# ELU stage of a graph network layer: work regrouped from one pair of edge groups per step to two

## The edit

PE now takes two pairs at a time: both transposes of lines, then both transposes of older sums, then both sums on 128x64 tiles. The sums lag one and two pairs, and the transposes of sums three and four. Two pairs of sums share one PSUM bank, and one ACT copy takes both. DVE does two ELUs first, then loads the four bases of two older pairs in one call and without the run-time bounds check, then a one-hot, four additions, and another one-hot. The exponents get six places in place of three, and the lines two in place of three. The diff is cut to the steps of PE, ACT and DVE; the rest adapts POOL and the end of the stage.

```diff
         zi_buf = edge_buf[:, 0:U, :]
-        f_buf = g_buf[:, 0:6, :]
-        m_buf = g_buf[:, 6:12, :]
+        f_buf = g_buf[:, 0:4, :]
+        m_buf = edge_buf[:, 2 * EB + 4:2 * EB + 4 + 2 * PU, :]
...
             turn(TURNS, SHORT)
 
+        def pairs_in(groups):
+
+            return PU if groups == U else SHORT // 2 + 1
+
+        def pair_form(it, q):
+
+            tail = isinstance(it, int) and it == TURNS and q == SHORT // 2
+            return (1, TAIL_ROWS) if tail else (2, P)
...
                 m = it * PU + q
-                f = q % NPS * 2
+                f = q % 2 * 2
...
                 pe.wait_ge(elu_ready, m + 1)
                 pe.wait_ge(hot_ready, m + 1)
-                wait(pe, rows_copied, m)
+                wait(pe, rows_copied, m - q % 2)
                 for k in range(K):
                     for g in range(groups):
-                        last = pe.matmul(ps[g * HALF:(g + 1) * HALF, 4, 0:C], one_hot[0:rows, q % NPS, g, k, :],
-                                         m_buf[0:rows, q % NPS * 2 + g, k * C:(k + 1) * C],
+                        last = pe.matmul(ps[g * HALF:(g + 1) * HALF, 4, q % 2 * C:(q % 2 + 1) * C], one_hot[0:rows, q % NPS, g, k, :],
+                                         m_buf[0:rows, 2 * q + g, k * C:(k + 1) * C],
                                          start=(k == 0), stop=(k == K - 1), tile_position=(0, g * HALF))
                 last.then_inc(win_ready, 1)
...
 
             def turn_c(it, groups):
-                for q in range(groups // 2):
-                    turn_lines(it, q, 2, P)
-                    before, slot = norm(it, q - 2, PU)
-                    if exists(before):
-                        windows(before, slot, 2, P)
-                    before, slot = norm(it, q - 3, PU)
-                    if exists(before):
-                        turn_windows(before, slot, 2)
+                for q in range(0, pairs_in(groups), 2):
+                    turn_lines(it, q, *pair_form(it, q))
+                    turn_lines(it, q + 1, *pair_form(it, q + 1))
+                    for ago in (4, 3):
+                        before, slot = norm(it, q - ago, PU)
+                        if exists(before):
+                            turn_windows(before, slot, 2)
+                    for ago in (2, 1):
+                        before, slot = norm(it, q - ago, PU)
+                        if exists(before):
+                            windows(before, slot, 2, P)
...
                 m = it * PU + q
                 act.wait_ge(lin_turned, m + 1)
-                wait(act, win_ready, m - NPS + 1)
-                f = q % NPS * 2
+                wait(act, win_ready, m - PU + 1)
+                f = 2 * q
                 b = q % 2 * 2
...
-            def copy_rows(it, q, groups):
+            def copy_rows(it, q):
+
                 m = it * PU + q
-                used = groups * HALF
+                act.wait_ge(win_ready, m + 2)
+                wait(act, win_turned, m)
+                act.activation(win_rows[:, :, :].rearrange("p b c -> p (b c)"), ps[:, 4, 0:2 * C], ACT.Copy).then_inc(rows_copied, 2)
+
+            def copy_last_rows():
+
+                m = TURNS * PU + SHORT // 2
                 act.wait_ge(win_ready, m + 1)
-                wait(act, win_turned, m - 2 + 1)
-                act.activation(win_rows[0:used, q % 2, :], ps[0:used, 4, 0:C], ACT.Copy).then_inc(rows_copied, 1)
+                act.wait_ge(win_turned, m - 1)
+                act.activation(win_rows[:, 0, :], ps[:, 4, 0:C], ACT.Copy).then_inc(rows_copied, 1)
+                act.activation(win_rows[0:HALF, 1, :], ps[0:HALF, 4, C:2 * C], ACT.Copy).then_inc(rows_copied, 1)
 
             def turn_c(it, groups):
-                for q in range(groups // 2):
-                    exponent(it, q, 2, P)
-                    before, slot = norm(it, q - 2, PU)
+                for q in range(0, pairs_in(groups), 2):
+                    before, slot = norm(it, q - 4, PU)
                     if exists(before):
-                        copy_rows(before, slot, 2)
+                        copy_rows(before, slot)
+                    exponent(it, q, *pair_form(it, q))
+                    exponent(it, q + 1, *pair_form(it, q + 1))
 
             act.wait_ge(flag_ready, 1)
             wide = act.value_load(flag[0:1, 0:1], min_val=0, max_val=N)
             act.wait_ge(bn1_ready, 1)
...
             def elu(it, q, groups, rows):
                 m = it * PU + q
-                f = q % NPS * 2
+                f = 2 * q
...
                     count(it, 2 * q), groups, rows, iota_row).then_inc(hot_ready, 1)
 
-            def add_window(it, q, g):
+            def load_bases(it, q, groups):
+
+                _, bases = nc.values_load_multi_w_load_instructions(
+                    base_row[0:1, ds(count(it, 2 * q), groups)], engines=(mybir.EngineType.DVE,), min_val=0, max_val=N - 1,
+                    skip_runtime_bounds_check_because="each base is the smallest node number of a group")
+                return bases
+
+            def add_window(it, q, g, base):
                 n = count(it, 2 * q + g)
-                base = dve.value_load(base_row[0:1, ds(n, 1)], min_val=0, max_val=N - 1)
                 dve.wait_ge(win_turned, it * PU + q + 1)
                 wait(dve, win_added, n)
                 table = agg[:, 0, ds(base, WIN)]
@@ -1356,21 +1377,22 @@
                 dve.wait_ge(cnt_step, 2)
                 dve.scalar_tensor_tensor(out=inv_part, in0=cnt_part, scalar=1.0, in1=inv_part, op0=ALU.min, op1=ALU.mult).then_inc(cnt_step, 1)
 
-            LAG_C = 3
             def turn_c(it, groups):
-                for q in range(groups // 2):
-                    elu(it, q, 2, P)
+                for q in range(0, pairs_in(groups), 2):
+                    elu(it, q, *pair_form(it, q))
+                    elu(it, q + 1, *pair_form(it, q + 1))
                     if isinstance(it, int) and it == 0 and q == 2:
                         invert_counts()
-                    before, slot = norm(it, q - LAG_C, PU)
+                    before, slot = norm(it, q - 4, PU)
                     if exists(before):
-                        add_window(before, slot, 0)
-                    if isinstance(it, int) and it == TURNS and q == SHORT // 2 - 1:
-                        sum_hot(TURNS, SHORT // 2, 1, TAIL_ROWS)
-                    else:
-                        sum_hot(*norm(it, q + 1, PU), 2, P)
+                        bases = load_bases(before, slot, 4)
+                    sum_hot(it, q + 1, *pair_form(it, q + 1))
                     if exists(before):
-                        add_window(before, slot, 1)
+                        for g in range(4):
+                            add_window(before, slot + g // 2, g % 2, bases[g])
+                    if not (isinstance(it, int) and it == TURNS and q + 2 == pairs_in(groups)):
+                        after, next_q = norm(it, q + 2, PU)
+                        sum_hot(after, next_q, *pair_form(after, next_q))
 
```

More of the change, by code:

```diff
@@ L82, in gnn_kernel @@
     SHORT = FULL - TURNS * U
-    assert TURNS >= 3 and SHORT == EB and FULL % H == 0
+    assert TURNS >= 3 and SHORT == EB and FULL % H == 0 and PU % 2 == 0 and (SHORT // 2 + 1) % 2 == 0
     LOOPED = TURNS * U
@@ L714, in line @@
                     pool.wait_ge(z_in[c], 16 * (it + 1))
-                wait(pool, lin_turned, m - NPS + 1)
+                wait(pool, lin_turned, m - 2 + 1)
             def line_now(it, q, groups, cols):
-                f = q % NPS * 2
+                f = q % 2 * 2
                 pool.tensor_scalar(f_buf[:, f:f + 2, :].rearrange("p a b -> p (a b)")[:, 0:cols],
@@ L723, in turn_c @@
             def turn_c(it, groups):
-                for q in range(groups // 2):
+                pairs = pairs_in(groups)
+                for q in range(pairs):
                     after, slot = norm(it, q + 2, PU)
+                    if it == TURNS and slot >= pairs:
+                        continue
                     following = (after, slot, 2, 2 * GE)
-                    if isinstance(it, int) and it == TURNS and slot == SHORT // 2:
+                    if after == TURNS and slot == SHORT // 2:
                         following = (TURNS, slot, 1, TAIL_E)
[L729 to L733, removed]
+                    line(*following)
+                    line_now(*following)
             pool.wait_ge(flag_ready, 1)
@@ L942, in _ @@
                 edge_turns(pe, turn_c)
-                turn_lines(TURNS, SHORT // 2, 1, TAIL_ROWS)
-                windows(TURNS, SHORT // 2 - 2, 2, P)
-                turn_windows(TURNS, SHORT // 2 - 3, 2)
                 windows(TURNS, SHORT // 2 - 1, 2, P)
-                turn_windows(TURNS, SHORT // 2 - 2, 2)
                 windows(TURNS, SHORT // 2, 1, TAIL_ROWS)
-                turn_windows(TURNS, SHORT // 2 - 1, 2)
-                turn_windows(TURNS, SHORT // 2, 1)
+                for q in range(SHORT // 2 - 3, SHORT // 2 + 1):
```

(8 more changed lines are left out.)

## What the kernel has to compute

```python
h = jnp.concatenate([x[row], edge_attr], axis=1)
h = h @ w1.T + b1
h = jax.nn.elu(batchnorm(h, bn1_w, bn1_b))
s = jax.ops.segment_sum(h, col, num_segments=n)
cnt = jax.ops.segment_sum(jnp.ones((h.shape[0],), h.dtype), col, num_segments=n)
agg = s / jnp.maximum(cnt, 1.0)[:, None]
out = jnp.concatenate([x, agg], axis=1) @ w2.T + b2
return jax.nn.elu(batchnorm(out, bn2_w, bn2_b))
```

## Baseline

| quantity | value |
|---|---|
| median of three runs | 2336.09 us |
| profiled execution, its own time | 2331.66 us |
| its span | 2329.8 us |
| PE busy in the span | 2077.4 us (89%) |
| DVE busy in the span | 1961.4 us (84%) |
| POOL busy in the span | 1609.6 us (69%) |
| ACT busy in the span | 849.4 us (36%) |
| ELU stage, 1850 to 2200 us: pairs handled | 154 |
| granted TensorE clock there | 1.00 of full |

### Its profile

The page is one execution under the profiler, slowest core; times in us unless marked ns, Lnnn a source line. Parts: engine busy times, 40 slices in busy tenths (PEclk is TensorE's granted clock), DMA queues, the critical chain, the costliest instruction groups (busy, mean ns, idle before and its releaser), DMA issues.

```text
span 2329.8 us, 54378 instructions
## 1 busy us (share of the span) xinstructions
PE 2077.4 (89%) x13765; PEld 1500.3 (64%) x13765; DVE 1961.4 (84%) x3807; ACT 849.4 (36%) x1301; POOL 1609.6 (69%) x1663
## 2 busy tenths in 40 slices
PE   6689999989889899998999898999886799999996
PEld 5456666666666566666666666666664688888873
DVE  6489898889988898898999888989875688888886
ACT  5322322323223333333333333322222455555554
POOL 5777777777777777777777777777777455555543
PEclk9799999999999999999999999999997899999997
DMA  7545555555555555555555555555554777777741
GB/s 203 171 157 185 180 176 172 180 173 189 172 180 168 180 185 170 179 181 167 190 175 180 170 180 179 173 181 181 168 174 145 247 249 249 248 245 249 240 152 56
DMA packets 180192, 431.03 MB, mean 185 GB/s; under 512 B 38859, under 2 KB 68171, under 8 KB 179960
## 3 DMA queue, kind: packets, MB, share of 16 engines
q1 hardware_dynamic: 132088, 335.39, 42.0%
q0 software_dynamic: 45024, 92.20, 14.1%
q10 hardware_dynamic: 2848, 0.92, 0.2%
HBM read 318.71 MB, written 109.66 MB: 184 GB/s over the span
## 4 chain that ended last, share of the span: by engine, by line
POOL 56%; issue 20%; PE 16%; DVEq 2%; DMA 2%; DVE 2%; ACT 1%; ACTq 0%; POOLq 0%; SPq 0%
POOL edge_buf L684 54%; PE ps L906 6%; PE ps L917 5%; DMA edge_buf<-p_table,src_idx 2%; DVEq L1344 2%; PE ps L927 1%; POOL edge_buf L719 1%; PE ps L981 1%; PE ps L869 1%; PE ps L870 1%; DVE agg L1348 0%; PE ps L982 0%; PE ps L857 0%; PE ps L837 0%; DVE one_hot L1269 0%
## 5 line engine op out<-in xcount | busy, mean ns | idle before, releaser
L684 POOL DMA_INDIRECT edge_buf<-p_table,src_idx x1407 | 1338.8, 952 | 439.1 <-issue 423.4
L1048 ACT ACTIVATE edge_buf<-ps,vecs 128x512 f32<-128x512 f32 x391 | 269.1, 688 | 1164.8 <-PE ps L857 1113.4
L1237 DVE TENSOR_SCALAR node_hot_a<-ps,node_id 128x512 fp32r<-128x512 f32 x607 | 425.5, 744 | 14.6 <-PE ps L870 11.3
L1237 DVE TENSOR_SCALAR node_hot_c<-ps,node_id 128x512 fp32r<-128x512 f32 x606 | 424.8, 744 | 14.9 <-PE ps L870 14.6
L857 PEld LDWEIGHTS ps<-ident,edge_buf 128*128 128x128 f32 x1417 | 171.3, 144 | 383.3 <-DMA edge_buf<-p_table,src_idx 277.2
L837 PE MATMUL ps<-edge_buf,wT 128*128 128x512 f32 x716 | 406.0, 650 | 0.0
L719 POOL TENSOR_SCALAR edge_buf<-edge_buf,bn_k 128x1024 f32<-128x1024 f32 x196 | 234.0, 1195 | 211.2 <-PE ps L906 195.7
L1227 DVE BATCH_NORM_STATS2 stats<-edge_buf 128x6 f32<-128x512 f32 x384 | 263.4, 686 | 126.9 <-ACT edge_buf L1048 121.4
L857 PE MATMUL ps<-ident,edge_buf 128*128 128x128 f32 x1417 | 228.0, 284 | 147.4 <-DMA edge_buf<-p_table,src_idx 146.6
L1237 DVE TENSOR_SCALAR node_hot_b<-ps,node_id 128x512 fp32r<-128x512 f32 x404 | 287.9, 744 | 17.0 <-PE ps L870 16.1
L1105 ACT ACTIVATE edge_buf<-ps,minus_one 128x1024 f32<-128x1024 f32 x196 | 218.1, 1113 | 196.6 <-PE ps L906 196.6
(11 more groups left out here) (118 smaller groups left out, 2376.9 us busy)
## 6 DMA issues: line engine op xcount, KB each, us to landing
edge_buf<-in_edge_attr SPq DMA_DIRECT2D x130, 768.0 KB
z_edges<-edge_buf SPq DMA_DIRECT2D x130, 768.0 KB
edge_buf<-z_edges SPq DMA_DIRECT2D x130, 768.0 KB, 4.3
win_rows<-p_table SPq DMA_DIRECT2D x1920, 0.5 KB
edge_buf<-p_table,src_idx POOLq DMA_INDIRECT x1407
edge_buf<-p_table ACTq DMA_DIRECT2D x1280, 0.5 KB
w_all<-in_src SPq DMA_DIRECT2D x33, 256.0 KB
p_table<-x_sb SPq DMA_DIRECT2D x7, 448.0 KB, 2.8
```

The lines of the kernel that those rows point to most:

```text
L684: pool.indirect_dma_start(out=g_buf[0:rows, r % U, k * C:(k + 1) * C], out_offset=None, in_=p_dram[:, :], in_offset=bass.IndirectOffsetOnA ...
L1048: act.activation(z_buf[:, n % EB, 0:edges], bank[:, 0:edges], ACT.Identity, bias=vecs[:, 5:6]).then_inc(saved, 1)
L1237: dve.tensor_scalar(node_hot[order % RING], src_bank[j % 2], node_id[:, a:a + 1], None, ALU.is_equal).then_inc(node_hot_ready, 1)
```

## Expected

VectorE was taken to bound the ELU stage: 4.34 us busy less 0.45 us overlap, plus waits between additions and the branch, about 4.44 us for two pairs, 11 us less over 98 steps; 2325 us predicted, range 2305 to 2348 us.

## On the chip

The edit hardly moved the run time (-0.27%).

The changed kernel takes 2327.22 us in the median of 12 runs (2324.29 to 2329.4), the kernel before 2332.97 us in 12 runs (2329.64 to 2337.69). The ratio is 0.9973, with a 95% interval of 0.9964 to 0.9982: a small gain, about half of the 11 us that were forecast. The profiled execution spans 2326.6 us, 3.2 us less than before.

A forecast was written before the change was run, and what follows sets the result against it.

The forecast's parts named there:

- VectorE sets the pace of the ELU stage, and fewer changes of tiling gain little: ELU stage: TensorE's loads and changes of tiling fall from 4.40 to 4.06 us for two pairs, little gain alone.
- The register idle for the bases shrinks: VectorE, ELU stage: 0.56 us of register idle for two pairs shrinks, bases loaded unchecked behind the second ELU (1.22 us).
- Four additions in a row, each waiting for the one before, some 0.30 us from one to the next: VectorE, ELU stage: dependent additions stand 0.30 us from one to the next, address work included, in place of 0.20 us.
- 4.44 us for two pairs: VectorE's step in the ELU stage, with the loop's branch: about 4.44 us for two pairs, 0.11 us less than before.
- the overlap of neighbours: VectorE, ELU stage: neighbouring instructions overlap by some 0.45 us for two pairs, taken off 4.34 us busy.
- A gain of 11 us over 98 such steps, with exponents and sums in time: Whole ELU stage: 0.11 us less per step, 11 us over 98; POOL and ScalarE slack and deeper exponent ring cover the lag.
- The way to the other side: VectorE additions 0.45 us apart, address work unhidden; two pairs 4.75 to 4.9 us, kernel near 2362 us; slower by over 0.3%: 0.22.

## Afterwards

### Why the prediction was half right

**VectorE sets the pace of the ELU stage, and fewer changes of tiling gain little: right.** With TensorE's four changes of tiling for two pairs put back into the changed kernel it took 2324.41 us (ratio 0.9966) against 2327.22 us (0.9973). TensorE's time saved at changes of tiling had turned into a wait for VectorE's additions, 34.7 us in a stretch of 350 us.

**The register idle for the bases shrinks: right.** In the kernel before, 43.0 us of "issue" stood ahead of the additions in that stretch; in the changed kernel none is left there. This is the cause of the gain, and it stands by itself: with nothing changed but the bases of each pair loaded in one unchecked call behind the ELU, the kernel took 2307.37 us, a ratio of 0.9891. In the changed kernel the run-time check makes the difference between a gain and none: with the check kept the kernel took 2337.2 us, a ratio of 1.0024.

**Four additions in a row, each waiting for the one before, some 0.30 us from one to the next: right, with the starts a little low.** From one start to the next they measured 0.34 to 0.40 us, but the row of four, up to the one-hot behind it, took 1.23 us in the mean, against four times 0.30 us. An addition itself lasts 0.20 us. The Trainium skill (Perfetto Trace Analysis, section DVE / Act Engine Instruction) says that an instruction's reported end is the acknowledgement of its write, and that the semaphore update still has to propagate after that. The trace agrees: 0.13 to 0.20 us lie between the end of an addition and the start of the next that waits for it, whereas the one-hot ahead and the first addition overlap by 0.09 us. Taken out of their row, with one such neighbour left, the kernel took 2315.17 us, 12 us less than the changed kernel.

**4.44 us for two pairs: right, in part by luck.** 4.43 us was measured. But the overlap of neighbours, put at 0.45 us, was some 0.35 us (an estimate from the mean durations and counts in the stretch of 350 us). The sum also needed about 0.55 us of idle time to reach 4.44 us, 0.40 us for the row of additions and the rest for the loop's branch and no named term; 0.45 us was there. Two misses of 0.1 us cancel. And 2325 us lies near the measured 2327.22 us because the forecast started from 2336.09 us, the median of three runs, where that of twelve is 2332.97 us.

**A gain of 11 us over 98 such steps, with exponents and sums in time: this is the step that failed.** 5.75 us were gained. The step took the steady pace for the whole stage. In the two traces the steady part did gain 10.1 us over 183 pairs, but 6.2 us had been lost by the 13th pair and 0.5 us more went at the end, so that the stage gained 3.4 us. The diff had a cause of the loss in plain sight. The inversion of the counts of edges, which happens once, stayed on the line behind the ELU of the stage's third pair, and that line now stands behind two ELUs. The DMA queue that fetches the second turn's edges waits for that inverse. So the fetch came 2.6 us later, GpSimd's second line of that turn ran at 24.45 us after the stage's start in place of 21.01 us, and TensorE idled for 4.69 and 3.39 us. With the inversion moved ahead of the two ELUs the kernel took 2322.24 us, and 3.4 of the 6.2 us came back in its trace.

TensorE's clock took part. After that idle time its granted clock was 0.50, that is 1.2 GHz in place of 2.4 GHz, from 1838 to 1848 us, and eight transposes took 1.97 us, against 1.06 us at the full clock. The kernel before had a slow stretch too, but a shorter one: 0.58 over 4 us, from 1834 to 1838 us. The Trainium skill (TensorE: Matmul & The Clock Gate, Part 1) says that an idle TensorE falls to 1.2 GHz; the trace agrees.

The clock also differed ahead of the inversion, from 1822 to 1826 us: 1.00 in the kernel before, 0.50 in the changed kernel. No run shows that the order of work decides this. With the bounds check kept, and with the additions taken apart, the changed order had 1.00 in that stretch, and the inversion began 10.87 and 10.64 us after the stage's first line; in the changed kernel it began at 11.75 us and in the kernel before at 9.17 us. So of the 2.6 us some 1.6 us belong to the additional ELU and about 1 us to the clock, an estimate from these four starts. By the 13th ELU little of that is left: it stood 42.50 us after the stage's first line in the changed kernel, and at 41.99 to 42.93 us in the three other kernels with the late inversion, whatever the clock. But with the bases alone changed, in the old order of work, it came as late (39.89 us) as with the inversion moved (39.14 us), against 36.28 us in the kernel before. The remaining 2.9 us at the start are thus not shown to be a price of the change; their cause stays open.

**The way to the other side**, additions 0.45 us apart and a kernel of 2362 us, did not come: they stand at 0.34 to 0.40 us, and no "issue" shows between them.

The main cause of the measured outcome: VectorE lost its register work for the bases, which gained 10.1 us in the steady part after the cost of a row of dependent additions; against this stood 6.2 us at the start, 3.4 us of them by the late inversion. Regrouping the work by two pairs contributed no gain that a run shows: the bases alone took 2307.37 us, 24 us less than the kernel before and some 20 us less than the whole change. Of these 20 us, taking the additions apart gave back 12 us and moving the inversion 5 us, each by itself; the two together were not run.

### What to carry to other kernels

Cost a change for its first iterations too: look for what happens once, such as an inversion or a constant, and ask which queue waits for it after the order has changed. When several things change together, find the one that acts on the engine that sets the pace, and try it alone. Small dependent instructions in a row cost their completion each time; put independent work between them.

### What the runs showed of the hardware

- With the two bases of a pair loaded unchecked behind an ELU of 1.22 us, no idle time was left ahead of 325 additions (43.3 us ahead of 307 with a checked load for each addition). With the run-time check, four bases loaded behind two ELUs cost 0.12 us more than without it, enough to undo the whole gain.
- Four dependent additions of 0.20 us took 1.17 us in two rows of three, and 1.34 us in the third; the same additions with one-hots between them had 12.5 us of idle time in a stretch of 350 us in place of 32.7 us.
- TensorE's granted clock fell to 0.50 after 4.69 us without work (in the kernel before, after 2.37 us) and was back at 1.00 in the stretch from 1849 us on. At the start of the stage, with 16 transposes behind the same pause of 4.67 to 4.68 us, the eight behind them took 1.06 us in one trace, and the next 16 took 3.65 us in another.
